# Attention in a two-layer tower: two PSUM banks for the heads' outputs, two instead of three for the scores

**Trace summary.** How to read it: one execution, slowest core, us unless ns; L and a number is a source line. 1 busy time by engine, 2 the same in 40 slices (tenths; PEclk the granted TensorE clock), 3 DMA queues, 4 the chain that set the end, 5 groups by cost and what they waited for, 6 DMA issues and landing times. The chain is left out here.

```text
span 4238.9 us, 88913 instructions
## 1 busy us (share of the span) xinstructions
PE 3951.1 (93%) x34676; PEld 1766.2 (42%) x34676; DVE 3237.1 (76%) x4091; ACT 2736.9 (65%) x5283; POOL 431.2 (10%) x797
## 2 busy tenths in 40 slices
PE   7799999999999975999999578999999999997898
PEld 5322222222222245888888432222222222223565
DVE  6899999999999835222222488999999999993998
ACT  4578888888888830333333346888888888884111
POOL 4000000000000000211111420000000000000000
PEclk9899999999999985999999788999999999999999
DMA  3311111111111021555555341111111111101000
GB/s 104 114 51 41 40 35 44 36 39 41 34 44 37 17 77 42 201 198 202 188 203 187 111 129 57 44 35 46 41 38 46 35 45 41 38 25 52 10 14 16
DMA packets 168112, 296.73 MB, mean 70 GB/s; under 512 B 71395, under 2 KB 123574, under 8 KB 162262
## 3 DMA queue, kind: packets, MB, share of 16 engines
q1 hardware_dynamic: 152596, 154.96, 12.4%
q0 software_dynamic: 14720, 136.33, 8.9%
q10 hardware_dynamic: 450, 0.63, 0.1%
HBM read 238.66 MB, written 52.30 MB: 69 GB/s over the span
## 5 line engine op out<-in xcount | busy, mean ns | idle before, releaser
L1144 DVE TENSOR_REDUCE B_tile_max<-B_ps_max 128x1 f32<-128x1024 f32 x1024 | 1205.3, 1220 | 89.1 <-PE B_ps_max L944 64.3
L1144 DVE TENSOR_REDUCE A_tile_max<-A_ps_max 128x1 f32<-128x1024 f32 x1024 | 1205.3, 1220 | 85.2 <-PE A_ps_max L944 60.1
L1122 ACT ACTIVATE B_probs<-B_ps_s 128x512 f32<-128x512 f32 x2048 | 1110.3, 596 | 179.8 <-PE B_ps_s L962 152.1
L1122 ACT ACTIVATE A_probs<-A_ps_s 128x512 f32<-128x512 f32 x2048 | 1110.3, 596 | 179.1 <-PE A_ps_s L962 152.3
L962 PE MATMUL B_ps_s<-B_q_rows,B_k_rows 105*32 105x512 bf16 x8192 | 629.2, 382 | 10.3 <-ACT B_probs L1122 10.3
L962 PE MATMUL A_ps_s<-A_q_rows,A_k_rows 99*32 99x512 bf16 x8192 | 628.8, 382 | 10.4 <-ACT A_probs L1122 10.4
L976 PE MATMUL B_ps_o<-B_probs,B_v_ones 128*32 128x512 f32 x4096 | 533.3, 595 | 12.5 <-ACT B_out_t L1128 9.7
L976 PE MATMUL A_ps_o<-A_probs,A_v_ones 128*32 128x512 f32 x4096 | 533.3, 595 | 12.5 <-ACT A_out_t L1128 9.7
L1801 DVE SCALAR_TENSOR_TENSOR Me_prod<-Me_ps_h,Me_wts,Me_gated 128x256 f32<-128x256 f32 (+3 forms) x301 | 130.7, 438 | 522.7 <-ACT Me_gated L1771 504.5
L1737 PE MATMUL Me_ps_h<-Me_rows_t,Me_wts 128*128 128x256 f32 (+3 forms) x2236 | 410.5, 344 | 8.1 <-DMA Me_wts<-in_experts,Me_which 8.1
L942 PE MATMUL B_ps_max<-B_k_rows,B_q_rows 54*128 54x512 bf16 x1024 | 372.5, 391 | 28.2 <-DVE B_tile_max L1144 26.3
(11 more groups left out here) (347 smaller groups left out, 3298.8 us busy)
## 6 DMA issues: line engine op xcount, KB each, us to landing
A_q_rows<-A_parts_q SPq DMA_DIRECT2D x128, 64.0 KB
A_spread<-A_all_inv SPq DMA_DIRECT2D x128, 64.0 KB, 2.0
B_q_rows<-B_parts_q SPq DMA_DIRECT2D x128, 64.0 KB
B_spread<-B_all_inv SPq DMA_DIRECT2D x128, 64.0 KB, 2.0
A_k_rows<-A_parts_k SPq DMA_DIRECT2D x63, 128.0 KB
B_k_rows<-B_parts_k SPq DMA_DIRECT2D x63, 128.0 KB
M_slot_out<-Me_outs SPq DMA_DIRECT2D x28, 256.0 KB
A_parts_q<-A_low_half SPq DMA_DIRECT2D x24, 256.0 KB, 2.6
```

The source lines that it names most:

```text
L1122: nc.scalar.activation(probs[:, n % PROBS, :], ps_s[bank_turn(h, n) % 3][:], ACT.Exp, scale=scale).then_inc(exp_done, 1)
L1144: nc.vector.tensor_reduce(tile_max[:, h.slot % 2, n // QB, n % QB // MW:n % QB // MW + 1], ps_max[p % 2][:].rearrange("p a n -> p (a n)"), ...
```

**Starting point.**

- time, median of 3 runs: 4242.55 us (4237.76 to 4242.58)
- profiled execution: time, span: 4240.72 us, 4238.9 us
- TensorE (PE) busy: 3951.1 us, 93%
- VectorE (DVE) busy: 3237.1 us, 76%
- ScalarE (ACT) busy: 2736.9 us, 65%
- GpSimd (POOL) busy: 431.2 us, 10%
- in the stretch 500 to 900 us, all attention A: PE, DVE, ACT busy: 396.20, 375.07, 345.95 of 400 us, granted clock 1.00
- in 2600 to 3000 us, all attention B: 395.68, 374.57, 345.47 of 400 us, granted clock 1.00

**Computes.**

```python
q, k, v = ...                                  # (2, 16, 2048, 16)
scores = einsum('bihd,bjhd->bhij', q, k) * SCALE     # layer 0
score = einsum('bhnd,bhmd->bhnm', q, k) / SCALE + bias[None]   # layer 1
attn = softmax(scores, axis=-1)
out = einsum('bhij,bjhd->bihd', attn, v)
```

**Change tried.** The bank that the third score block had becomes a second bank for the heads' outputs. Block n of a head now has bank n mod 2 and waits for the exponential of block n - 2, where it waited for that of n - 3; the function that turned three banks over heads of 64 blocks goes. Heads take turns with the output banks, and the product with v of a head waits for the copy of the head two before, where it waited for the head before. Sizes and counts of all instructions stay.

```diff
--- before.py
+++ after.py
@@ -564,9 +564,9 @@
         bo = low_half[0][:, 1024:1536].bitcast(F32)
 
         ps_max = [pm(f"ps_max{s}", [128, MW, 512], F32) for s in range(2)]
-        ps_s = [pm(f"ps_s{s}", [128, 512], F32) for s in range(3)]
-        ps_o = pm("ps_o", [128, 512], F32)
-        banks = ps_s + [ps_o]
+        ps_s = [pm(f"ps_s{s}", [128, 512], F32) for s in range(2)]
+        ps_o = [pm(f"ps_o{s}", [128, 512], F32) for s in range(2)]
+        banks = ps_s + ps_o
 
         wq_in = sem("wq_in")
         w_in = sem("w_in")
@@ -618,10 +618,6 @@
             for c in range(heads):
                 step(Head(0, c), min(3, heads - 1 - c))
 
-        def bank_turn(h, n):
-
-            return (h.c - 1) % 4 * NB + n
-
         def ahead_of(j, after):
 
 
@@ -950,30 +946,27 @@
                     pe.wait_ge(loaded[h.slot], h.fills * 16 * LOADS)
                     pe.wait_ge(max_in_place[h.slot], 16 * PLACES * h.fills)
 
-                x = bank_turn(h, n)
-                if h.first and n < 3:
-                    pe.wait_ge(drained[x % 3], units.rounds(x % 3))
-                elif x >= 3:
-                    pe.wait_ge(exp_done, h.n * NB + n - 2)
+                if h.first and n < 2:
+                    pe.wait_ge(drained[n], units.rounds(n))
                 else:
-                    pe.wait_ge(exp_done, h.n * NB - (0, 2, 1)[x])
+                    pe.wait_ge(exp_done, h.n * NB + n - 1)
                 kt, qb = n // QB, n % QB
                 for c in range(0, 128, 32):
-                    m = nc.tensor.matmul(ps_s[x % 3][c:c + 32, :], k_rows[h.slot][0:KM, kt * 128 + c:kt * 128 + c + 32],
+                    m = nc.tensor.matmul(ps_s[n % 2][c:c + 32, :], k_rows[h.slot][0:KM, kt * 128 + c:kt * 128 + c + 32],
                                          q_rows[h.slot][0:KM, qb * 512:(qb + 1) * 512], start=True, stop=True)
                 m.then_inc(scored, 1)
 
             def times_v(h, kt):
                 if kt == 0:
                     pe.wait_ge(v_ready, h.n + 1)
-                    if h.first:
-                        pe.wait_ge(drained[3], units.rounds(3))
+                    if h.at_least(2):
+                        pe.wait_ge(out_copied, h.n - 1)
                     else:
-                        pe.wait_ge(out_copied, h.n)
+                        pe.wait_ge(drained[2 + h.n], units.rounds(2 + h.n))
                 pe.wait_ge(exp_done, h.n * NB + (kt + 1) * QB)
                 for qb in range(QB):
                     n = (kt * QB + qb) % PROBS
-                    m = nc.tensor.matmul(ps_o[32 * qb:32 * qb + 32, :], v_ones[h.slot][:, kt, :], probs[:, n, :],
+                    m = nc.tensor.matmul(ps_o[h.slot % 2][32 * qb:32 * qb + 32, :], v_ones[h.slot][:, kt, :], probs[:, n, :],
                                          start=kt == 0, stop=kt == KT - 1)
                 m.then_inc(pv_done, 1)
 
@@ -1119,13 +1112,13 @@
                 act.wait_ge(scored, h.n * NB + n + 1)
                 if n % QB == 0 and (h.at_least(1) or n >= PROBS):
                     act.wait_ge(pv_done, h.n * KT + n // QB - PROBS // QB + 1)
-                nc.scalar.activation(probs[:, n % PROBS, :], ps_s[bank_turn(h, n) % 3][:], ACT.Exp, scale=scale
+                nc.scalar.activation(probs[:, n % PROBS, :], ps_s[n % 2][:], ACT.Exp, scale=scale
                                      ).then_inc(exp_done, 1)
 
             def copy_out(h):
                 act.wait_ge(pv_done, (h.n + 1) * KT)
                 act.wait_ge(normed, h.n + 1)
-                nc.scalar.copy(out_t[h.slot % 2][:], ps_o[:]).then_inc(out_copied, 1)
+                nc.scalar.copy(out_t[h.slot % 2][:], ps_o[h.slot % 2][:]).then_inc(out_copied, 1)
 
             def step(h, after):
                 for n in range(NB):
```

**After the run.** Slower: a run takes 3.1% more time than it did.

The kernel after takes 4371.57 us (4370.58 to 4374.69, 4 runs) against 4242.57 us (4237.76 to 4242.75, 4 runs) on the same chip: ratio 1.0308, 95% interval 1.029 to 1.0326, 129.0 us slower. The profiled span is 4369.7 us. In the stretch 500 to 900 us, attention A alone, the granted clock is 1.00 as before, and all three engines are less busy: TensorE 388.74 us of 400, VectorE 358.06, ScalarE 329.07. No engine has more work; each waits longer.

A forecast was written before the change was run, and what follows sets the result against it. The prediction took a loop between ScalarE and TensorE, 2.54 us a key tile, to set the pace. 4242.6 + 205 (tiles) - 19 (boundaries) = 4429, lowered to 4420 us for slack; 8 times in 10 between 4360 and 4475.

The forecast's parts named there:

- One score block, by estimate 0.20 to 0.25 us, enters the loop of ScalarE and TensorE: Each key tile: with two banks block two waits for the tile before's fourth exponential and runs ahead of the product, adding 0.20 to 0.25 us.
- A tile's 2.54 us becomes about 2.74: Key tile's time, read as one ScalarE-TensorE loop of 2.55 us, grows to about 2.74; 1024 tiles x 0.20 = 205 us.
- such a slack: In each tile's loop TensorE also waits for VectorE; this could hide some of the cost, so 4429 became 4420 us.
- The boundary between heads: Between heads the product waits for the outputs' copy, about 0.5 us; 0.3 us x 64 = 19 us taken back.
- VectorE's 2.35 us of a tile then has slack: VectorE's two reductions of maxima need 2.35 us a tile, which leaves slack once the tile takes about 2.74.
- The sum: Whole kernel: 4242.6 + 205 - 19 = 4429 us, stated as 4420 for small slack in the loop.
- The case of a faster kernel: Extra score block fits TensorE's waits for VectorE, no tile grows, boundaries save 32 us: 4210 us; faster by over 0.2%: 4%.

The follow-up runs named there:

- run 1024: Not a follow-up run: part of "a loop that is run 1024 times", once per key tile, 2 layers x 32 heads x 16 tiles = 1024.

**Why the prediction was right, and where a size was off.**

The main cause. The kernel after is 129.0 us slower because one score block more stands in a loop that is run 1024 times. A head has 16 key tiles of four score blocks, numbered 0 to 3, and in the kernel after the time of a tile is one turn of this loop: block 3's exponential ends, TensorE computes block 1 of the next tile (it shares its bank with block 3 and waits for that exponential), then the product with v, then block 2, then ScalarE takes the exponentials of blocks 2 and 3. With three banks block 1 waited for block 2's exponential only, and TensorE was already at it when block 3's ended. With half of block 1 computed, the kernel after took 4267.6 us; with half of block 3, which relieves TensorE by as much, 4375.2; with the whole blocks 4371.6. So half of block 1 is worth 107.6 us, 0.105 us a tile, the whole block 0.21 us by that, and the timeline of the kernel after shows it in each turn as 0.22 us. A tile grew from 2.503 to 2.667 us.

- One score block, by estimate 0.20 to 0.25 us, enters the loop of ScalarE and TensorE: right. It is the distance of the wait that puts it there, not the number of banks. With three score banks and one output bank, but each block waiting for the exponential two before, the kernel took 4399.8 us; with two score banks and one output bank 4392.8 us; both with a tile of 2.667 us. The Trainium skill, "Perfetto Trace Analysis", section "Optimizing Tensor Performance", advises that independent matmul groups rotate through different PSUM banks, so that one bank is emptied while the next is filled. The traces agree: in the kernel after, TensorE is at blocks 0 and 1 from 1031.78 to 1032.67 while ScalarE is at its exponentials from 1031.13 to 1033.32. Here the depth of the rotation counts as well: two banks rotate too, and the tile is 0.16 us longer than with three.

- A tile's 2.54 us becomes about 2.74: the growth was mis-sized, 0.20 forecast, 0.164 measured. The step that failed was to take one tile's 2.54 us as the length of the loop, with blocks 0 and 1 "already through" when block 3's exponential ended. In the tile that was read they were not: that exponential ended at 1011.14 us, TensorE was at blocks 0 and 1 until 1011.30, and the product stood 0.10 us behind its weights; in the tile before it was 0.02, and that tile took 2.46 us. The mean tile was 2.503 us, and the loop itself was 2.46: with reductions over half the columns the kernel before ran at 2.463 us a tile (4172.9 us in all). The rest was TensorE held up by VectorE's reduction ahead of the second fill of a tile for the row maxima. So a little over 0.20 us entered the loop (2.463 to 2.667), the first 0.04 of it replaced that hold-up, and 1024 x 0.164 = 168 us remained where 205 were forecast. The prediction named such a slack, but took off only 9 us for it (4429 to 4420), from no row, where the traces show 0.04 x 1024 = 41.

- The boundary between heads, where the product waits for the copy of the outputs, gives back 0.3 us a head, 19 us: right in kind, too small. A head was 40.56 us against 16 tiles of 2.503, a boundary of 0.51 us; after the change it is 42.62 against 16 of 2.667, no boundary at all. That is 36 us. The second output bank as such gives only 21 of them (4392.8 us without it, 4371.6 with it). The rest comes of the longer loop, in which block 1 is computed while ScalarE copies the outputs: with one output bank and two score banks the copy delayed the product by 0.3 us, and by 0.5 in the kernel before.

- VectorE's 2.35 us of a tile then has slack: right. Its idle time ahead of the reductions went from 85.2 to 144.8 us a layer. The granted clock was 1.00 in both kernels in the stretch 500 to 900 us.

- The sum: +168 - 36 = +132 us by the traces, +129.0 measured, against +177 in the predicted time. Both misses have the same sign, and so the time came out in the low part of the range, 4360 to 4475. The case of a faster kernel, in which the extra block fits into TensorE's waits for VectorE, failed because those waits made a tile only 0.04 us longer than the loop, and the block is 0.21.

**What to carry to other kernels.**

When a rotation of buffers gets shorter by one, look for the first instruction that now waits for the same event as something already in the critical loop, and stands ahead of it in an in-order engine: here its full length joined the loop, and only the slack that the loop had left was taken off. Take the loop's own length from its pieces and compare it with the mean time of a turn over many turns; the difference is slack that the addition eats first. A wait that shows up once in 16 turns (here the copy of a head's outputs, 0.5 us) is a poor thing to buy with 0.16 us in every turn.

**What the runs showed that was not expected.**

- Changing between TensorE's fills for the row maxima (48 rows by 128 columns, two at once) and the other matmuls (32 columns, four at once) costs TensorE about 0.1 us each time: a fill takes 0.32 us start to start when scores or the product follow and 0.22 when a fill follows; two score blocks take 0.55 ahead of a fill and 0.44 ahead of the product. Parting the two fills in the kernel before (the second one moved behind blocks 0 and 1), with no other change, made it 4362.7 us instead of 4240.4. The Trainium skill, "TensorEngine Tiling (Array Packing)", section "Key Properties", says that a change of the tiling mode drains TensorE; the 0.1 us here agree with that, though no run here tells the drain from another cost of the change.

- Three score banks, and two waits ahead of each score block, one for the exponential three before and one for that two before: the first says nothing that the second does not, and having it too cost 83.5 us (4483.2 against 4399.8 us with the second alone), 0.082 us for the four blocks of a tile. In the timeline the weights of block 1 load 0.11 us after the exponential's end with two waits, and 0.06 with one. The Trainium skill, "Perfetto Trace Analysis", section "Identifying Dependency Chains", notes that an instruction that waits for several engines may get a separate semaphore instruction ahead of it. The case here is a near one, as both waits were on one semaphore of ScalarE; no run shows whether such an instruction is what the 83.5 us paid for.

```profile
1007.84 2.27 ACT L1124 ACTIVATE A_probs<-A_ps_s 128x512 f32<-128x512 f32 x4 [0.48 <-PE A_ps_s L964]
...
1009.04 0.13 PEld L964 LDWEIGHTS A_ps_s<-A_q_rows,A_k_rows 99*32 99x32 bf16 x4 [0.36 <-ACT A_probs L1124]
```

- Moving a fill between block 1 and the product in the kernel after cost 438.5 us (4810.1 us, one run), 0.45 us in a tile: 0.22 for the fill and two changes of 0.1 us, all inside the loop. In the kernel before, where the loop is not closed over block 1, the same move cost 122 us.
